# Reading the second operands of two VectorE passes from PSUM instead of SBUF

**Profiler page.** The page is one execution under the profiler, slowest core; times in us unless marked ns, Lnnn a source line. Parts: engine busy times, 40 slices in busy tenths (PEclk is TensorE's granted clock), DMA queues, the critical chain, the costliest instruction groups (busy, mean ns, idle before and its releaser), DMA issues.

```text
span 11316.5 us, 209784 instructions
## 1 busy us (share of the span) xinstructions
PE 9366.4 (83%) x63844; PEld 8031.6 (71%) x63844; DVE 8665.1 (77%) x42277; ACT 6116.9 (54%) x19221; POOL 8041.4 (71%) x8259
## 2 busy tenths in 40 slices
PE   6778888888888888888888888888888888888764
PEld 4667777777777777777777777777777777777643
DVE  4555668788887888878787888878788887878667
ACT  2444555555565555555555555555555555555432
POOL 4777777777777777777777777777777777777500
PEclk7888999999999999999999999999999999999865
DMA  2333333333333333333333333333333333333200
GB/s 71 108 105 108 110 107 107 108 108 106 108 108 107 108 108 109 107 107 108 107 108 108 109 107 108 108 106 107 108 109 106 107 108 108 108 105 105 74 2 2
DMA packets 441888, 1136.72 MB, mean 100 GB/s; under 512 B 134864, under 2 KB 162000, under 8 KB 440656
## 3 DMA queue, kind: packets, MB, share of 16 engines
q0 software_dynamic: 393216, 1074.27, 33.0%
q1 hardware_dynamic: 47568, 49.04, 1.5%
HBM read 1118.57 MB, written 4.19 MB: 99 GB/s over the span
## 4 chain that ended last, share of the span: by engine, by line
POOL 63%; issue 21%; PE 8%; ACT 5%; DVE 3%; POOLq 0%; DMA 0%; SPq 0%; DVEq 0%; ACTq 0%
POOL G L371 63%; PE bank L461 2%; ACT dg L601 2%; PE bank L463 2%; PE bank L537 1%; PE bank L391 1%; ACT prT L596 1%; PE bank L450 1%; ACT pr L592 1%; DVE hh L918 1%; ACT sg L631 1%; PE bank L543 0%; DVE h L842 0%; DVE h L799 0%; ACT hT L662 0%
## 5 line engine op out<-in xcount | busy, mean ns | idle before, releaser
L371 POOL DMA_INDIRECT G<-in_table,row x8192 | 8033.9, 981 | 2615.6 <-issue 2614.4
L461 PE MATMUL bank<-dg,G 128*128 128x128 f32 x16384 | 3498.4, 298 | 677.6 <-issue 541.9
L463 PE MATMUL bank<-G,dg 128*128 128x128 f32 x16384 | 3434.9, 294 | 0.0
L461 PEld LDWEIGHTS bank<-dg,G 128*128 128x128 f32 x16384 | 2778.7, 213 | 823.2 <-issue 665.4
L463 PEld LDWEIGHTS bank<-G,dg 128*128 128x128 f32 x16384 | 2763.0, 212 | 0.0
L601 ACT ACTIVATE dg<-ident,wt 128x128 f32<-128x128 f32 x8192 | 2497.5, 399 | 0.0
L596 ACT ACTIVATE prT<-bank 128x512 f32<-128x512 f32 (+3 forms) x1536 | 780.1, 539 | 1524.1 <-PE bank L391 1523.7
L440 PE MATMUL bank<-kT,qz 128*128 128x512 f32 x2048 | 1098.0, 619 | 48.0 <-ACT qz L587 42.7
L450 PE MATMUL bank<-vv,prT 128*128 128x16 f32 x8192 | 1034.9, 267 | 52.9 <-ACT prT L596 52.9
L450 PEld LDWEIGHTS bank<-vv,prT 128*128 128x128 f32 x8192 | 1000.7, 199 | 102.6 <-ACT prT L596 81.3
L799 DVE SCALAR_TENSOR_TENSOR h<-sg,hh 128x512 f32<-128x512 f32 x464 | 321.8, 693 | 902.4 <-ACT sg L631 898.9
(11 more groups left out here) (155 smaller groups left out, 15490.5 us busy)
## 6 DMA issues: line engine op xcount, KB each, us to landing
G<-in_table,row POOLq DMA_INDIRECT x8192
adjA<-in_adj SPq DMA_DIRECT2D x64, 256.0 KB, 2.9
adjB<-in_adj SPq DMA_DIRECT2D x64, 256.0 KB
xin<-in_x SPq DMA_DIRECT2D x16, 256.0 KB, 3.0
x<-in_x SPq DMA_DIRECT2D x16, 256.0 KB, 3.4
out_y<-xo SPq DMA_DIRECT2D x16, 256.0 KB, 2.5
wcq<-in_wcq SPq DMA_DIRECT2D x1, 512.0 KB, 5.7
wco<-in_wco SPq DMA_DIRECT2D x1, 512.0 KB, 6.5
```

The costliest lines, as they stand in the source:

```text
L371: gp.indirect_dma_start(out=G[i][:, j, :], out_offset=None, in_=a["table"][:, :], in_offset=bass.IndirectOffsetOnAxis(ap=row[i][:, j:j + 1 ...
L461: pe.matmul(psK, G[i][:, j, 0:D], dg[:, j, :], start=j == 0, stop=j == TOPK - 1, skip_group_check=True)
L463: last = pe.matmul(psV, dg[:, j, :], G[i][:, j, D:2 * D], start=False, stop=j == TOPK - 1, skip_group_check=True)
```

**Timings so far.**

| What | Value |
|---|---|
| Time, median of 3 (lowest to highest) | 11331.09 us (11329.15 to 11333.28) |
| Profiled execution: time, span | 11318.28 us, 11316.5 us |
| Busy: PE, DVE, ACT, POOL | 9366.4, 8665.1, 6116.9, 8041.4 us |
| Chain that ended last | POOL 63%, issue 21%, PE 8%, ACT 5%, DVE 3% |
| POOL, gather L371 | 8192 issues, idle before them 2614.4 us, of which the longest stretch 119.8 us |
| DVE, `hit` by position and ramp, L899 | 512 times, mean 1039 ns |
| DVE, `hit` by candidates' rows, L912 | 512 times, mean 1047 ns |
| DVE, the feed-forward step's passes on SBUF alone, L842 and L799 | 480 times at 682 ns, 464 times at 693 ns |
| Gathers: first and last start | 131.8 us, 10660.6 us |

**Task.**

```python
scores, idx = jax.lax.top_k(sim, PK_TOPK)
idx0 = idx[0]
idx1 = idx[1] * NUM_KEYS
index = (idx0[..., :, None] + idx1[..., None, :]).reshape(b, n, HEADS, PK_TOPK * PK_TOPK)
score = (scores[0][..., :, None] + scores[1][..., None, :]).reshape(b, n, HEADS, PK_TOPK * PK_TOPK)
final_scores, pk_idx = jax.lax.top_k(score, FINAL_TOPK)
final_indices = jnp.take_along_axis(index, pk_idx, axis=-1)
final_scores = jax.nn.softmax(final_scores, axis=-1)
...
k = jnp.einsum('bnhk,bnhkd->bnhd', kv_scores, keys_table[ind])
v = jnp.einsum('bnhk,bnhkd->bnhd', kv_scores, values_table[ind])
```

**Modification.** A copy of the ramp is put once into bank 7 of PSUM, the bank that also holds the outputs of the two attention stages' heads. The candidates' rows are written into the same bank rather than into SBUF. The first pass over `hit` reads the ramp, and the second pass the candidates' rows, from there. The five small instructions that form the candidates' rows, and the first pass, are moved behind the scaling of the slot's heads, next to the second pass. The number of VectorE instructions in a slot, their shapes and their types stay as they were.

```diff
-        cand, candr, candi = sb("cand", [P, NC]), sb("candr", [P, NC]), sb("candi", [P, NC])
+        cand, candr = sb("cand", [P, NC]), sb("candr", [P, NC])
...
         psO = [bank[7][:, 0:HD], bank[7][:, HD:2 * HD]]
+
+        iotap, candp = bank[7][:, P:P + NC], bank[7][:, 2 * P:2 * P + NC]
...
             need(put(dve.memset(hT[:, P:2 * P], 1.0)))
+            need(put(dve.tensor_copy(iotap, iota[:])))
...
                     for i0, r, c in GROUPS:
...
-                        dve.tensor_tensor(cand[:, dst].rearrange("p (r c) -> p r c", c=c), grid(top, 0), grid(top, 1), ALU.add)
-                        ac = put(dve.scalar_tensor_tensor(out=candi[:, dst].rearrange("p (r c) -> p r c", c=c), in0=grid(topi, 1),
-                                                          scalar=float(NKEYS), in1=grid(topi, 0), op0=ALU.mult, op1=ALU.add))
+                        ac = put(dve.tensor_tensor(cand[:, dst].rearrange("p (r c) -> p r c", c=c), grid(top, 0, i0, r, c),
+                                                   grid(top, 1, i0, r, c), ALU.add))
                         lo += r * c
...
-                if T is not None:
-                    need(b)
-                    b = put(dve.tensor_tensor(hit[:], pos[:].rearrange("p (j c) -> p j c", c=1).to_broadcast([P, TOPK, NC]),
-                                              iota[:].rearrange("p (j c) -> p j c", j=1).to_broadcast([P, TOPK, NC]), ALU.is_equal))
                 for g in range(2):
                     if stage[g] is not None:
...
                 if T is not None:
+                    lo = 0
+                    for i0, r, c in GROUPS:
+                        dst = slice(lo, lo + r * c)
+                        ac = put(dve.scalar_tensor_tensor(out=candp[:, dst].rearrange("p (r c) -> p r c", c=c),
+                                                          in0=grid(topi, 1, i0, r, c), scalar=float(NKEYS),
+                                                          in1=grid(topi, 0, i0, r, c), op0=ALU.mult, op1=ALU.add))
+                        lo += r * c
                     need(b)
-                    b = put(dve.tensor_tensor(hit[:], hit[:], candi[:].rearrange("p (j c) -> p j c", j=1)
+                    b = put(dve.tensor_tensor(hit[:], pos[:].rearrange("p (j c) -> p j c", c=1).to_broadcast([P, TOPK, NC]),
+                                              iotap.rearrange("p (j c) -> p j c", j=1).to_broadcast([P, TOPK, NC]), ALU.is_equal))
+                    need(b)
+                    b = put(dve.tensor_tensor(hit[:], hit[:], candp.rearrange("p (j c) -> p j c", j=1)
                                               .to_broadcast([P, TOPK, NC]), ALU.mult))
```

More of the change, by code:

```diff
@@ L792, in slot, with grid @@
                     put(dve.tensor_copy(xg[:, u[1], :], xa[:, u[1], :]))
+                def grid(t, k, i0, r, c):
+                    return t[:, 0, i0:i0 + r].rearrange("p (r c) -> p r c", c=1).to_broadcast([P, r, c]) if k == 0 else \
+                        t[:, 1, 0:c].rearrange("p (r c) -> p r c", r=1).to_broadcast([P, r, c])
                 def negmax(g, src):
@@ L847, in slot @@
                     for i0, r, c in GROUPS:
-                        def grid(t, k):
-                            return t[:, 0, i0:i0 + r].rearrange("p (r c) -> p r c", c=1).to_broadcast([P, r, c]) if k == 0 else \
-                                t[:, 1, 0:c].rearrange("p (r c) -> p r c", r=1).to_broadcast([P, r, c])
                         dst = slice(lo, lo + r * c)
-                        dve.tensor_tensor(cand[:, dst].rearrange("p (r c) -> p r c", c=c), grid(top, 0), grid(top, 1), ALU.add)
-                        ac = put(dve.scalar_tensor_tensor(out=candi[:, dst].rearrange("p (r c) -> p r c", c=c), in0=grid(topi, 1),
-                                                          scalar=float(NKEYS), in1=grid(topi, 0), op0=ALU.mult, op1=ALU.add))
+                        ac = put(dve.tensor_tensor(cand[:, dst].rearrange("p (r c) -> p r c", c=c), grid(top, 0, i0, r, c),
+                                                   grid(top, 1, i0, r, c), ALU.add))
                         lo += r * c
```

**Outcome.** Faster: a run takes 1.3% less time than it did.

The kernel takes 11177.01 us (median of 4 runs, 11174.76 to 11180.13), beside 11330.12 us for the kernel before (4 runs in the same comparison). The ratio is 0.9865, 95% interval 0.9848 to 0.9882: 153 us, or 1.35%, less.

What follows compares the result with a forecast made beforehand. GpSimd was taken to bound the kernel wherever it gathers. Holds of 180 us (hit passes) and 127 us (feed-forward) made 307 against 280 us lost, so hit passes were scaled to 150: 11331 - 150 = 11181; predicted 11185 us, range 11125 to 11270.

Steps and rivals of the forecast that it cites:

- The main cause: GpSimd's gathers bound the kernel; VectorE passes with two SBUF operands hold back their starts, so shorter gathers shorten the program.
- The rule of two operands in SBUF: A VectorE pass with two SBUF tensor operands holds a gather's start (1.79 us); one with a PSUM operand does not (0.94).
- The two passes cost about one hit: Hit passes start 1.24 us apart, about one gather period, so a gather held by the first next starts after the second.
- The size: Hit passes' holds at random phase: 0.35 us a slot, 180 us in 512 slots, scaled to some 150 us.
- the 280 us that all gathers lose against the median: GpSimd's 8192 gathers have median 947 ns but mean 981 ns, so about 280 us are lost in all.
- The two feed-forward passes: VectorE's two feed-forward passes hold gathers about 0.135 us each, 127 us, and this cost remains after the change.
- VectorE's own cost: VectorE's own work hardly grows, perhaps 0.05 us a pass; its order shifts by under 2 us in a slot.
- The way to the other side: Later passes lengthen the VectorE, ScalarE and TensorE loop by 1.04 us where heads come late: about 11400 us; slower 0.07.

**Why the prediction was right, and which sizes in it were off.**

- **The main cause.** The forecast was 11185 us, and 11177.0 us were measured. As the prediction had it, VectorE's two passes over the hit table, of 1.04 us each with both operands in SBUF, held back the start of GpSimd's gathers, and the gathers set the pace: their idle time is the same before and after (2615.6 and 2616.8 us), so what a gather takes less comes off the kernel's time. In the kernel before, 326 of 8192 gathers were held by them, for 147 us in all; with the second operands in PSUM none is, although more gathers begin inside the passes. Counted to 0.2 us before a pass's end, 248 gathers began inside the first pass before the change and took 1.50 us in the mean; 396 did after it, and the longest took 0.96 us. The time fell by 153 us (11330.1 to 11177.0), the profiled span by 139.3 us and the gathers' busy time by 141.0 us. With the new order but both operands in SBUF the kernel took 11349 us, beside 11324 us for the kernel before: the place of the operand makes the gain, and the order does not.

- **The rule of two operands in SBUF.** The prediction said that a VectorE pass with two tensor operands in SBUF holds back a gather's start and one with an operand in PSUM does not. It read this off two cases, a gather of 1.79 us and one of 0.94 us. The whole trace bears it out: the feed-forward step's two passes on SBUF alone held 366 gathers of the kernel before, while of the third pass over the table (a reduction with one SBUF operand), 425 gathers began inside, and took 0.95 us in the mean. The Trainium skill, page "SBUF — State Buffer", section "Who interferes with whom", states the same: a VectorE instruction with two SBUF inputs contends with a GpSimd instruction that reads SBUF, and one with at most one SBUF input, outside VectorE's two-port modes, does not. The gather reads its row numbers from SBUF, and these traces agree for the passes named here. One SBUF operand is not always harmless, though: in the kernel before, the instruction that makes the attention masks (a TENSOR_SCALAR on one SBUF tensor) held 42 gathers for 7.2 us, and a copy from SBUF to SBUF held 24 for 0.9 us. What sets these apart from the reduction, no run here tests.

- **The two passes cost about one hit.** The prediction had the second pass shielded by the first, since they start one gather period apart (1.24 us). This was a decisive step, and it held: 138.9 us were held under the first pass and 8.0 us under the second; with the first pass's operand alone moved to PSUM, 112.7 us were held under the second, and the kernel took 11292 us. Whoever moves only the operand of the pass under which the time is counted gets about 32 us in the new order (11324 to 11292 us), not 139.

- **The size.** The prediction summed the hit passes' holds as if gathers began at a random phase, 180 us. That was too high; scaling it down to 150 us, so that the sum fits the 280 us that all gathers lose against the median, put it near the 147 us measured. In part this was luck: the scaling left out what other instructions hold (17 us before the change), and gave the feed-forward passes 9 us too much. The phase is not random: before the change a gather began in the first pass, to 0.1 us before its end, in 273 of 512 slots, where random phase gives about 0.94/1.25 x 512 = 385, but with a longer mean hold (0.51 us, not 0.47). The two feed-forward passes were given 127 us and held 118 us before and 114 us after; they remain, as forecast.

- **VectorE's own cost** was taken as perhaps 0.05 us a pass, and a pass itself took under 0.01 us more (median 1039 to 1045 and 1046 to 1054 ns). But VectorE's busy time rose from 8665.1 to 8749.7 us, 0.17 us a slot. With the new order and both operands in SBUF it was 8750.5 us, so the new order makes this and not the place of the operand: the second pass now follows right behind the first and overlaps less with its neighbours in the records. As GpSimd is the limit, no effect of it on the time is seen.

- **The way to the other side.** As the strongest way to a slower kernel, about 11400 us, the prediction named that the passes put later lengthen the loop of VectorE, ScalarE and TensorE where the heads' outputs come late. The later place is in the trace, but it did not delay the gathers: they waited no longer than before (2616.8 us idle, beside 2615.6). VectorE's wait before it scales the heads grew, as the pass that had filled it moved behind it; with the new order and both operands in SBUF it was 258.9 us as well. Line of the kernel before, then after (idle us in total, times):

```profile
  PE bank L450: 47.2, 16
```

```profile
  PE bank L452: 232.3, 271
```

  These 185 us of new idle time are on an engine that waits elsewhere for less. Its wait for ScalarE at the start of the feed-forward step fell from 964.0 to 655.4 us (waits of VectorE, before and after: engine, line, releaser, us in total, times, longest):

```profile
DVE h L799 <- ACT sg L631: 964.0, 355, 8.8
```

```profile
DVE h L806 <- ACT sg L633: 655.4, 310, 6.2
```

- **A small term that was not seen.** The median gather rose from 947 to 949 ns, which over 8192 gathers is 16 us given back. The runs with only part of the change have 946 to 947 ns. Each is one profiled execution, and what makes the difference is left open.

**What to carry to other kernels.**

Where GpSimd issues indirect gathers back to back and sets the pace, look at the gathers that take longer than the median and at what VectorE runs when they begin: here passes with two tensor operands in SBUF held them, and moving one operand to PSUM freed them at under 0.01 us a pass on VectorE. Take all such passes that follow each other at about the gather's period together: the first shields the next, so the time counted under one in a trace is not what it is worth alone. An order of work that a PSUM bank demands can add waits and busy time on VectorE without cost, as it did here, as long as GpSimd stays the limit.

**What the runs showed of the hardware that was not expected.**

A held gather goes on before the pass has ended by the records: over the 1518 gathers held by a hit pass in the four traces that have such holds (the kernel before, the order alone, and either operand alone in PSUM), the time above the median runs out 0.127 us before the pass's end in the median, and 0.123 to 0.131 us before it in 9 of 10. This is also why a gather slips in between two passes that start 1.08 us apart: with the new order and both operands in SBUF, 38 gathers began in that gap, and none took over 0.95 us. The Trainium skill's page "SBUF — State Buffer", section "Summary: rules for kernel authors", says that the second of the two instructions to issue blocks until the first finishes; the records here show nearly that, less 0.13 us.

The hold is one way in time. In the kernel before, 375 of the first passes begin 0.05 us or more into a gather: the passes took 1.04 us in the mean and 1.06 at most, and none of the gathers took over 0.96 us. So the beginning of a gather is what is open to the hold. By the rule just named from the Trainium skill, the pass, as the second to issue, would have waited for the gather's end; these records show no such wait. A gather that is still held when a second pass on SBUF follows at once stays held: 18 gathers that met a small instruction on SBUF just ahead of the first pass took 1.9 us each (14 and 4 of them in the two runs with the new order and the ramp in SBUF).

The Trainium skill's page "SBUF — State Buffer", section "Who interferes with whom", tells of a probe in which `tensor_copy` stalled DMA and `tensor_tensor` did not. For these indirect gathers `tensor_tensor` does (0.51 us in the mean for a gather that begins in the first pass), so what that probe saw does not carry over to them.
